# Identity and bias selector made on VectorE instead of GpSimd, in a recommender kernel

## The chip, the cores and the metric

The kernel runs on one core of a Trainium2 chip. The metric is device time in microseconds (us) of one execution; lower is better. The core's engines are TensorE (PE; its weight loads are shown as PEld), VectorE (DVE), ScalarE (ACT), GpSimd (POOL) and SyncE (SP). Each runs its own list of instructions in order, and they meet through semaphores. DMA transfers are started from SyncE, ScalarE and GpSimd.

## The reference

```python
def ref(sequence_ids, emb_table, proj_w, proj_b):   # (512, 200) ints, (12500, 512), (512, 12500), (12500,)
    valid = sequence_ids < emb_table.shape[0]
    safe_ids = jnp.where(valid, sequence_ids, 0)
    seq_emb = emb_table[safe_ids] * valid[..., None]
    denom = jnp.maximum(valid.sum(axis=1, keepdims=True), 1.0)
    user_repr = seq_emb.sum(axis=1) / denom
    return user_repr @ proj_w + proj_b               # (512, 12500), float32
```

For each of 512 users it averages the embedding rows of the valid ids, and multiplies the mean with a projection matrix. The ids are drawn between 35 and 109962 and the table has 12500 rows, so about one id in nine is valid.

## The kernel before

The users are four tiles of 128, one user a partition. VectorE turns each id into a key, 12500 minus the id, so that valid ids have positive keys, and takes the eight largest keys of every user at a time. A group of eight is a round; its ids go into `pick`. GpSimd then starts eight indirect DMAs (`gather`, L255), each of which fetches one row of the table for each of the 128 users into a slot of `rows`; a round has to wait for its picks. An invalid pick lies outside the table and its row is skipped. How many rounds a tile needs is found out on the chip.

Tile 0's first three rounds are summed by TensorE: the row of slot k is multiplied by a diagonal matrix (`make_diagonals`, L612: the identity `ident` times a weight and the user's share), and the sum arises in PSUM (L392). All other rows are added by VectorE (L583, L580). `mean` (L618, L620) finishes a tile's sum, TensorE turns it (L405, with `ident` as the other operand), and ScalarE and VectorE split it into a high and a low part (`user_hi`, `user_lo`).

The projection goes over the 12500 columns in 5 steps of 5 chunks of 500. SyncE loads a chunk of the weights into `w_raw` (five buffers), ScalarE copies it rounded to `w_hi` (L472), VectorE takes the rest into `w_lo` (`take_low`, L603), and TensorE multiplies three products (L423 to L425). The legs FIRST, SECOND, THIRD, FOURTH, FOURTH_2 and LAST go forth with tiles 0, then 0 and 1, and then 2; there the bias comes in as a matmul of its own (L420): `pick_row[:, j, :]`, a matrix with ones in row j and row 32 + j, selects chunk j's bias out of `bias_parts`, which holds its high part in partitions 0 to 4 and its low part in partitions 32 to 36 and is zero elsewhere. The legs BACK_LAST to BACK_PAIR go back for the tiles that are missing; there VectorE adds the bias (L801) from a copy in all partitions that GpSimd makes with `partition_broadcast` (L335), behind the last mean.

At the start, GpSimd's list is two iotas (L248, L249), which write ramps of whole numbers into the last weight buffer, the clearing of `bias_parts` (L251), and then the gathers. VectorE waits for the ids (L627), makes keys (L630) and the first two rounds' picks (`first_refill`: L565, L567), counts valid ids, waits for the ramps, compares the one with 0 for `ident` (L640), makes the denominator and the share, clears `acc` (L647), makes eight diagonals and, with L644 and L652, `pick_row`. SyncE starts the loads of the ids, the bias and four weight chunks; the load of the fifth, whose buffer holds the ramps, waits for `ident` and `pick_row` (L204, L205). ScalarE rounds the bias into `bias_parts` (L513) once that is cleared and then copies three weight chunks, the last two behind tile 0's `user_high`.

Of the kernel before, what the change touches and what calls it, by code (L numbers as in the profile page):

```python
# [5 lines left out]
ALU = mybir.AluOpType  # L6
ACT = mybir.ActivationFunctionType
AX = mybir.AxisListType
F32 = mybir.dt.float32
F32R = mybir.dt.float32r  # L10
I32 = mybir.dt.int32
U32 = mybir.dt.uint32

P = 128
# [3 lines left out]
LEFT, RIGHT, ALL = range(HALF), range(HALF, SLOTS), range(SLOTS)  # L18
RING = 5
LOW = 32  # L20


def build_program(nc, ids_dram, table_dram, weight_dram, bias_dram, out_dram):
# [23 lines left out]
    with ExitStack() as ctx:  # L47
        def sb(name, shape, dt):
            return ctx.enter_context(nc.sbuf_tensor(name, shape, dt))
# [4 lines left out]
        def sem(name):  # L54
            return ctx.enter_context(nc.semaphore(name))
# [28 lines left out]
        w_raw = sb("w_raw", [P, RING, depth, chunk], F32)  # L84
# [4 lines left out]
        bias_parts = sb("bias_parts", [P, steps, chunk], F32R)  # L89
        bias_flat = bias_parts[:, :, :].rearrange("p i n -> p (i n)")  # L90
        bias_raw = out_sb[:, :, :]
        pick_row = sb("pick_row", [P, RING, P], F32R)
        ident = sb("ident", [P, P], F32)
        share_diagonal = sb("share_diagonal", [P, P], F32)

        room = w_raw[:, RING - 1, :, :].rearrange("p k n -> p (k n)")
        ramp = room[:, 0:RING * P].bitcast(I32)
        pick_low = room[:, RING * P:2 * RING * P]
        ramp_sq = room[:, 2 * RING * P:(2 * RING + 1) * P].bitcast(I32)

        bias_wide = rows[:, 0, :, :].rearrange("p k n -> p (k n)")[:, 0:RING * chunk].rearrange(
            "p (j n) -> p j n", n=chunk)
# [5 lines left out]

        ids_landed = sem("ids_landed")
        bias_landed = sem("bias_landed")  # L110
        ramps_made = sem("ramps_made")
        keys_made = sem("keys_made")
        counted = sem("counted")
        count_steps = sem("count_steps")
        bias_cleared = sem("bias_cleared")
        pick_row_steps = sem("pick_row_steps")
        ident_made = sem("ident_made")
# [61 lines left out]
        def columns(leg, i, j):  # L179
            return bass.ds(i * (-RING * chunk) + (leg[3] * RING + j) * chunk, chunk)  # L180
# [15 lines left out]
        @block.sync  # L196
        def _(sp):
            sp.dma_start(ids[:, :, :], ids_dram.rearrange("(t p) s -> p t s", p=P)).then_inc(ids_landed, 16)
            sp.dma_start(bias_raw[0:RING], bias_view).then_inc(bias_landed, 16)
            sp.dma_start(bias_raw[LOW:LOW + RING], bias_view).then_inc(bias_landed, 16)  # L200

            for j in range(RING):
                if j == RING - 1:
                    sp.wait_ge(ident_made, 1)  # L204
                    sp.wait_ge(pick_row_steps, 2)  # L205
                sp.dma_start(w_raw[:, j], w_view[:, :, columns(FIRST, 0, j)]).then_inc(w_landed[j], 16)

            def load(leg, i, j):
                n = i + leg[2]
                sp.wait_ge(w_hi_ready[j], n)  # L210
                sp.wait_ge(w_lo_ready[j], n)
                sp.dma_start(w_raw[:, j], w_view[:, :, columns(leg, i, j)]).then_inc(w_landed[j], 16)  # L212

            def load_bias(leg, i, m):

                if not (isinstance(m, int) and m == 0):
                    sp.wait_ge(bias_wide_ready[RING - 1], m)
                at = columns(leg, i, 0)
                sp.dma_start(bias_row, bias_line[:, bass.ds(at.start, RING * chunk)]).then_inc(bias_row_landed, 16)


            for j in range(RING):
                load(SECOND, 0, j)
            sp.wait_ge(tiles_landed, 2)
            for j in range(RING):
                load(THIRD, 0, j)
            for j in range(RING):
                sp.wait_ge(rows_added[2], HALF + j * HALF)
                load(FOURTH, 0, j)
            for q, leg in ((2, LAST), (3, BACK_FIRST)):  # L230
                sp.wait_ge(tiles_landed, q + 1)
                for j in range(RING):
                    load(leg, 0, j)
            sp.wait_ge(mean_steps[3], 1)
            load_bias(BACK_LAST, 0, 0)
            load_bias(BACK_FIRST, 0, 1)
            for j in range(RING):
                load(BACK_FOURTH, 0, j)
            load_bias(BACK_FOURTH, 0, 2)
            with sp.Fori(0, 2) as i:  # L240
                for j in range(RING):
                    load(BACK_PAIR, i, j)
                load_bias(BACK_PAIR, i, i + 3)
# [1 line left out]

        @block.gpsimd
        def _(pool):
            pool.iota(ramp_sq, [[-1, P]], base=0, channel_multiplier=1).then_inc(ramps_made, 1)  # L248
            pool.iota(ramp.rearrange("p (j m) -> p j m", m=P), [[-1, RING], [0, P]], base=0,  # L249
                      channel_multiplier=1).then_inc(ramps_made, 1)  # L250
            pool.memset(bias_parts[:, :, :].bitcast(F32), 0.0).then_inc(bias_cleared, 1)  # L251

            def gather(q, h, slots):
                for k in slots:
                    pool.indirect_dma_start(  # L255
                        rows[:, h, k, :], None, table_dram,
                        bass.IndirectOffsetOnAxis(pick[:, q, h, k:k + 1].bitcast(U32), 0),
                        bounds_check=items - 1, oob_is_err=False).then_inc(row_landed[q][h][k], 16)
# [199 lines left out]
        def _(act):  # L458
# [52 lines left out]
            act.wait_ge(bias_landed, 32)  # L511
            for lo in (0, LOW):
                act.activation(bias_parts[lo:lo + RING], bias_raw[lo:lo + RING], ACT.Copy).then_inc(bias_rounded, 1)  # L513
# [27 lines left out]
        def _(dve):  # L541
# [80 lines left out]
            def user_low(q):  # L622
                dve.wait_ge(user_hi_ready[q], 1)
                dve.tensor_tensor(user_lo[:, q], user_ps[q % PAIR][:, :, :], user_hi[:, q].bitcast(F32), ALU.subtract  # L624
                                  ).then_inc(user_lo_ready[q], 1)

            dve.wait_ge(ids_landed, 16)  # L627

            for lot in (slice(0, 1), slice(1, tiles)):
# [6 lines left out]
            first_refill(0, 0)  # L636
            first_refill(0, 1)
            dve.tensor_reduce(count[:, :], valid, AX.X, ALU.add).then_inc(counted, 1)
            dve.wait_ge(ramps_made, 2)
            dve.tensor_scalar(ident[:, :], ramp_sq, 0.0, None, ALU.is_equal).then_inc(ident_made, 1)  # L640

            dve.wait_ge(counted, 2)
            dve.tensor_scalar(denom[:, :], count[:, :], 1.0, None, ALU.max).then_inc(count_steps, 1)
            dve.tensor_scalar(pick_low, ramp, float(LOW), None, ALU.is_equal).then_inc(pick_row_steps, 1)  # L644
            dve.wait_ge(count_steps, 1)
            dve.reciprocal(share[:, :], denom[:, :]).then_inc(count_steps, 1)
            dve.memset(acc[:, 0, :, :], 0.0).then_inc(acc_cleared, 1)  # L647
            dve.wait_ge(count_steps, 2)
            dve.wait_ge(ident_made, 1)
            make_diagonals(0)  # L650
            dve.wait_ge(pick_row_steps, 1)
            dve.scalar_tensor_tensor(out=pick_row[:, :, :].rearrange("p j m -> p (j m)"), in0=ramp, scalar=0.0,  # L652
                                     in1=pick_low, op0=ALU.is_equal, op1=ALU.add).then_inc(pick_row_steps, 1)
            dve.tensor_scalar(share_diagonal[:, :], ident[:, :], share[:, 0:1], None, ALU.mult
                              ).then_inc(share_diagonal_ready, 1)

# [38 lines left out]
            dve.wait_ge(bias_rounded, 2)  # L695
            low = slice(LOW, LOW + RING)
            dve.tensor_tensor(bias_parts[low], bias_raw[low], bias_parts[low].bitcast(F32), ALU.subtract
# [135 lines left out]
```

## Time and profile before

| | |
|---|---|
| three runs, median (lowest to highest) | 399.82 us (399.8 to 401.26) |
| the profiled execution | 399.73 us |
| its span, first to last instruction | 398.1 us |
| mean granted TensorE clock | 0.926 of full speed |
| busy: TensorE, VectorE, ScalarE, GpSimd | 325.4, 253.7, 122.3, 220.2 us |

The span is 1.6 us shorter than the execution's own time. A row of a timeline gives the start in us, the duration in us, the engine, the line of the kernel, the operation, what it writes and reads, with shapes, and how many instructions are merged in it; in brackets stands for how long the engine was idle before it and what ended the idle time. "issue" there means that the engine waited for nothing that the profile shows. The chain of waits is followed back from the last instruction of the program to what released each step. GpSimd's spans are rough.

### The profile page before, as it was taken

The page shows a single profiled execution, that of the slowest core. Times are in us where ns is not written, and L with a number is a line of the kernel's source. Part 1 is how long each engine was busy: PE and PEld are TensorE (multiplying, and loading weights), DVE is VectorE, ACT ScalarE, POOL GpSimd, SP SyncE. Part 2 cuts the span into 40 slices and gives each one's busy share as a digit, 9 for nine tenths or more (in the row PEclk, how much of TensorE's full clock was granted, in tenths as well). Part 3 has the DMA queues.
Part 4 walks back from the last instruction along what each step waited for, and adds up shares of the span by engine and source line. Part 5 has one row for each costly group of instructions (what it writes and reads, how often), then busy time and mean ns, then how long its engine had stood idle before and what let it go on. Part 6 is the DMA issues. An engine that isn't in the chain of part 4 may idle for free.

```text
span 398.1 us, 4604 instructions
## 1 busy us (share of the span) xinstructions
PE 325.4 (82%) x1475; PEld 269.9 (68%) x1475; DVE 253.7 (64%) x384; ACT 122.3 (31%) x107; POOL 220.2 (55%) x172
## 2 busy tenths in 40 slices
PE   0396545996007999999999999997599999999996
PEld 0295434874005888888888888885488888888885
DVE  4749457788756699986019984500895449867422
ACT  1720004751001455551148221130531136432100
POOL 0878878788778888883378887100771010830000
PEclk9999685999555999999999999999599999999999
DMA  7985816995209999945998563593299867971322
GB/s 227 350 285 153 301 45 208 356 320 171 54 2 346 395 398 400 388 145 155 400 405 305 165 206 104 153 395 125 88 380 402 307 219 269 396 269 75 129 77 103
DMA packets 49982, 96.25 MB, mean 242 GB/s; under 512 B 7155, under 2 KB 43557, under 8 KB 49953
## 3 DMA queue, kind: packets, MB, share of 16 engines
q1 hardware_dynamic: 24358, 46.64, 32.6%
q0 software_dynamic: 11200, 23.71, 18.0%
q10 hardware_dynamic: 14400, 25.61, 17.2%
q8 instruction: 11, 0.18, 0.2%
q14 instruction: 13, 0.11, 0.1%
HBM read 83.34 MB, written 25.60 MB: 274 GB/s over the span
## 4 chain that ended last, share of the span: by engine, by line
PE 31%; issue 26%; POOL 23%; DMA 12%; DVE 3%; POOLq 2%; SPq 2%; DVEq 0%
POOL rows L255 22%; PE out_ps L423 9%; PE out_ps L425 9%; PE out_ps L424 9%; DMA rows<-table_dram,pick 8%; PE user_ps L392 3%; DMA rows<-bias_dram 3%; SPq L212 1%; DMA ids<-ids_dram 1%; DVE w_lo L603 1%; DVE acc L583 1%; POOLq L255 1%; POOLq L190 0%; POOLq L192 0%; DVEq L192 0%
## 5 line engine op out<-in xcount | busy, mean ns | idle before, releaser
L255 POOL DMA_INDIRECT rows<-table_dram,pick x140 | 184.2, 1316 | 53.9 <-issue 52.4
L423 PE MATMUL out_ps<-w_hi,user_hi 128*128 128x500 f32 x400 | 157.9, 395 | 7.1 <-DVE w_lo L603 7.1
L425 PE MATMUL out_ps<-w_hi,user_lo 128*128 128x500 f32 x400 | 158.3, 396 | 0.0
L424 PE MATMUL out_ps<-w_lo,user_hi 128*128 128x500 f32 x400 | 157.7, 394 | 0.0
L603 DVE TENSOR_TENSOR w_lo<-w_raw,w_hi 128x2000 fp32r<-128x2000 f32 x45 | 101.3, 2254 | 21.5 <-ACT w_hi L472 20.3
L472 ACT ACTIVATE w_hi<-w_raw 128x2000 fp32r<-128x2000 f32 x45 | 84.4, 1882 | 97.1 <-PE out_ps L425 64.2
L583 DVE SCALAR_TENSOR_TENSOR acc<-rows,keep,acc 128x512 f32<-128x512 f32 x110 | 77.5, 747 | 24.3 <-DMA rows<-table_dram,pick 22.0
L423 PEld LDWEIGHTS out_ps<-w_hi,user_hi 128*128 128x128 f32 x400 | 76.9, 192 | 23.1 <-issue 7.5
L424 PEld LDWEIGHTS out_ps<-w_lo,user_hi 128*128 128x128 f32 x400 | 76.7, 192 | 16.5
L425 PEld LDWEIGHTS out_ps<-w_hi,user_lo 128*128 128x128 f32 x400 | 76.7, 192 | 15.8
L335 POOL PARTITION_BROADCAST rows<-rows x25 | 32.8, 1390 | 85.5 <-DMA rows<-bias_dram 29.1
L801 DVE TENSOR_TENSOR out_sb<-out_ps,rows 128x500 f32<-128x500 f32 x45 | 30.2, 673 | 50.7 <-PE out_ps L425 31.8
L482 ACT ACTIVATE out_sb<-out_ps 128x500 f32<-128x500 f32 x55 | 32.0, 581 | 73.3 <-PE out_ps L425 70.0
L392 PE MATMUL user_ps<-acc,rows 128*128 128x128 f32 x192 | 27.0, 305 | 12.0 <-DMA rows<-table_dram,pick 10.2
L392 PEld LDWEIGHTS user_ps<-acc,rows 128*128 128x128 f32 x192 | 25.5, 216 | 13.8 <-DMA rows<-table_dram,pick 13.8
L420 PE MATMUL out_ps<-bias_parts,pick_row 128*128 128x500 f32 x55 | 22.5, 409 | 5.7 <-issue 5.7
L476 ACT ACTIVATE user_hi<-user_ps 128x512 fp32r<-128x512 f32 x4 | 2.4, 595 | 65.1 <-PE user_ps L398 41.5
L405 PE MATMUL user_ps<-ident,acc 128*128 128x128 f32 x12 | 2.3, 326 | 23.1 <-DVE acc L620 23.1
L405 PEld LDWEIGHTS user_ps<-ident,acc 128*128 128x128 f32 x12 | 1.7, 165 | 23.8 <-DVE acc L620 23.5
L420 PEld LDWEIGHTS out_ps<-bias_parts,pick_row 128*128 128x128 f32 x55 | 10.5, 191 | 9.4 <-issue 7.5
L624 DVE TENSOR_TENSOR user_lo<-user_ps,user_hi 128x512 fp32r<-128x512 f32 x4 | 2.8, 688 | 19.9 <-ACT user_hi L476 19.9
L382 PE MATMUL count_ps<-ident,count 128*1 128x128 f32 x8 | 1.9, 415 | 13.0 <-DVE ident L640 13.0
(50 smaller groups left out, 74.1 us busy)
## 6 DMA issues: line engine op xcount, KB each, us to landing
w_raw<-weight_dram SPq DMA_DIRECT2D x45, 1000.0 KB, 8.4
logits_dram<-out_sb ACTq DMA_DIRECT2D x100, 250.0 KB, 3.8
rows<-table_dram,pick POOLq DMA_INDIRECT x140, 4.8
ids<-ids_dram SPq DMA_DIRECT2D x1, 400.0 KB, 4.1
out_sb<-bias_dram SPq DMA_DIRECT2D x2, 48.8 KB
rows<-bias_dram SPq DMA_DIRECT2D x5, 9.8 KB
```

Source lines behind the costliest of these rows:

```text
L255: pool.indirect_dma_start(rows[:, h, k, :], None, table_dram, bass.IndirectOffsetOnAxis(pick[:, q, h, k:k + 1].bitcast(U32), 0), bounds_ch ...
L335: pool.partition_broadcast(bias_wide[:, j, :], bias_row[:, j * chunk:(j + 1) * chunk]).then_inc(bias_wide_ready[j], 1)
L392: mm = pe.matmul(user_ps[0][:, k, :], rows[:, r % 2, n, k * P:(k + 1) * P], diagonals[:, n, :], start=(r == 0 and n == 0 and k == 0), stop ...
L420: pe.matmul(out_ps[b][:, :], pick_row[:, j, :], bias_flat[:, at], start=True, stop=False)
L423: pe.matmul(out_ps[b][:, :], hi, w_hi[:, j, k, :], start=(not forth and k == 0), stop=False)
L424: pe.matmul(out_ps[b][:, :], hi, w_lo[:, j, k, :], start=False, stop=False)
L425: mm = pe.matmul(out_ps[b][:, :], lo, w_hi[:, j, k, :], start=False, stop=(k == depth - 1))
L472: act.activation(w_hi[:, j], w_raw[:, j], ACT.Copy).then_inc(w_hi_ready[j], 1)
L482: act.activation(out_sb[:, b, :], out_ps[b][:, :], ACT.Copy).then_inc(out_copied[b], 1)
L583: dve.scalar_tensor_tensor(out=total, in0=row, scalar=weight, in1=total, op0=ALU.mult, op1=ALU.add).then_inc(rows_added[q], 1)
L603: dve.tensor_tensor(w_lo[:, j], w_raw[:, j], w_hi[:, j].bitcast(F32), ALU.subtract).then_inc(w_lo_ready[j], 1)
L801: dve.tensor_tensor(out_sb[:, b, :], out_ps[b][:, :], bias_wide[:, j, :], ALU.add).then_inc(out_copied[b], 1)
```

## The change

`ramp` and `place_in_quad` become small float tiles of their own. VectorE makes them ahead of its wait for the ids: `ramp[p, m] = m` by a memset of one column and seven additions, each of which doubles the width and waits for the one before; `place_in_quad` by VectorE's transpose, which works in blocks of 32 by 32, so that column 0 holds each partition's place in its group of 32. Four comparisons, one for each group of 32 partitions, make `ident`. A memset and a comparison make `pick_row`, and the clearing of `bias_parts` goes to VectorE too. GpSimd has gathers and broadcasts alone. The fifth weight chunk's load loses its two waits.

```diff
-        room = w_raw[:, RING - 1, :, :].rearrange("p k n -> p (k n)")
-        ramp = room[:, 0:RING * P].bitcast(I32)
-        pick_low = room[:, RING * P:2 * RING * P]
-        ramp_sq = room[:, 2 * RING * P:(2 * RING + 1) * P].bitcast(I32)
+        ramp = sb("ramp", [P, P], F32)
+        place_in_quad = sb("place_in_quad", [P, QUAD], F32)
...
             for j in range(RING):
-                if j == RING - 1:
-                    sp.wait_ge(ident_made, 1)
-                    sp.wait_ge(pick_row_steps, 2)
                 sp.dma_start(w_raw[:, j], w_view[:, :, columns(FIRST, 0, j)]).then_inc(w_landed[j], 16)
...
         def _(pool):
-            pool.iota(ramp_sq, [[-1, P]], base=0, channel_multiplier=1).then_inc(ramps_made, 1)
-            pool.iota(ramp.rearrange("p (j m) -> p j m", m=P), [[-1, RING], [0, P]], base=0,
-                      channel_multiplier=1).then_inc(ramps_made, 1)
-            pool.memset(bias_parts[:, :, :].bitcast(F32), 0.0).then_inc(bias_cleared, 1)
...
+            dve.memset(ramp[:, 0:1], 0.0).then_inc(ramp_steps, 1)
+            made, width = 1, 1
+            while width < P:
+                dve.wait_ge(ramp_steps, made)
+                dve.tensor_scalar(ramp[:, width:2 * width], ramp[:, 0:width], float(width), None, ALU.add
+                                  ).then_inc(ramp_steps, 1)
+                made, width = made + 1, 2 * width
+            dve.wait_ge(ramp_steps, made)
+            dve.transpose(place_in_quad[:, :], ramp[:, 0:QUAD]).then_inc(ramp_steps, 1)
+            dve.wait_ge(ramp_steps, made + 1)
+            for a in range(P // QUAD):
+                here = slice(a * QUAD, (a + 1) * QUAD)
+                ins = dve.tensor_scalar(ident[here, :], ramp[here, :], float(-a * QUAD), place_in_quad[here, 0:1],
+                                        ALU.add, ALU.is_equal)
+            ins.then_inc(ident_made, 1)
+            dve.memset(pick_row[2 * QUAD:, :, :].bitcast(F32), 0.0).then_inc(pick_row_steps, 1)
+            dve.tensor_scalar(pick_row[0:2 * QUAD], ramp[0:2 * QUAD, 0:RING].to_broadcast([2 * QUAD, RING, P]),
+                              place_in_quad[0:2 * QUAD, 0:1], None, ALU.is_equal).then_inc(pick_row_steps, 1)
+            dve.memset(bias_parts[:, :, :].bitcast(F32), 0.0).then_inc(bias_cleared, 1)
             dve.wait_ge(ids_landed, 16)
...
-            dve.wait_ge(ramps_made, 2)
-            dve.tensor_scalar(ident[:, :], ramp_sq, 0.0, None, ALU.is_equal).then_inc(ident_made, 1)
...
-            dve.tensor_scalar(pick_low, ramp, float(LOW), None, ALU.is_equal).then_inc(pick_row_steps, 1)
...
-            dve.wait_ge(pick_row_steps, 1)
-            dve.scalar_tensor_tensor(out=pick_row[:, :, :].rearrange("p j m -> p (j m)"), in0=ramp, scalar=0.0,
-                                     in1=pick_low, op0=ALU.is_equal, op1=ALU.add).then_inc(pick_row_steps, 1)
```

## Rows read from the trace of the kernel before

**Rows 1.** The page: span, and busy time of TensorE.
```profile
span 398.1 us, 4604 instructions
PE 325.4 (82%) x1475; PEld 269.9 (68%) x1475; DVE 253.7 (64%) x384; ACT 122.3 (31%) x107; POOL 220.2 (55%) x172
```

**Rows 2.** Busy time by stretch; last: granted clock, DMA share, GB/s.
```profile
0.70:9.70 9.00, 0.00 (x0) 0.00 (x0) 4.42 (x17) 1.28 (x1) 0.00 (x0) 1.00 0.84 240
98.00:123.30 25.30, 1.14 (x5) 0.77 (x5) 18.49 (x33) 1.15 (x2) 20.11 (x18) 0.55 0.25 74
123.30:275.60 152.30, 152.30 (x666) 125.97 (x666) 94.57 (x145) 56.46 (x64) 95.51 (x69) 0.99 0.79 286
275.60:283.00 7.40, 0.33 (x2) 0.02 (x1) 3.33 (x3) 1.87 (x1) 4.19 (x4) 0.66 0.09 35
283.00:288.30 5.30, 5.29 (x13) 4.28 (x14) 5.30 (x4) 3.46 (x2) 3.31 (x2) 0.51 0.35 105
288.30:398.10 109.80, 106.29 (x469) 87.68 (x467) 64.50 (x60) 30.45 (x17) 25.28 (x20) 1.00 0.64 238
```

**Rows 3.** Timeline of the first 18 us, and tile 1's last gather and turn.
```profile
0.34 0.10 POOL L825 MEMSET const-uint8-127<- 128x1 uint8 x1
...
4.88 0.65 DVE L630 TENSOR_SCALAR keys<-ids 128x200 f32<-128x200 int32 x2 [4.88 <-DMA ids<-ids_dram]
...
6.19 0.16 DVE L565 TENSOR_SCALAR first<-top 128x8 f32<-128x8 f32 x1
6.39 0.17 DVE L567 TENSOR_SCALAR pick<-first 128x8 int32<-128x8 f32 x1
...
7.00 0.37 DVE L572 MAX8 top<-keys 128x8 f32<-128x200 f32 x1
...
9.76 0.23 POOL L248 IOTA w_raw<- 128x128 int32 x1 [9.31 <-issue]
...
10.58 2.17 POOL L251 MEMSET bias_parts<- 128x2500 f32 x1
10.66 2.17 DVE L640 TENSOR_SCALAR ident<-w_raw 128x128 f32<-128x128 int32 x1 [1.20 <-POOL w_raw L249]
...
12.95 1.45 POOL L255 DMA_INDIRECT rows<-table_dram,pick  x1 [0.20 <-issue]
...
13.42 0.91 DVE L647 MEMSET acc<- 128x1024 f32 x1 [0.16 <-issue]
14.26 2.01 DVE L612 TENSOR_SCALAR acc<-ident,keep,share 128x128 f32<-128x128 f32 x8
...
16.18 0.81 DVE L652 SCALAR_TENSOR_TENSOR pick_row<-w_raw 128x640 fp32r<-128x640 int32 x1
...
18.27 4.67 PE L392 MATMUL user_ps<-acc,rows 128*128 128x128 f32 x24 [3.41 <-DMA rows<-table_dram,pick]
...
116.50 1.25 POOL L255 DMA_INDIRECT rows<-table_dram,pick  x1 [0.30 <-issue]
121.03 1.11 PE L405 MATMUL user_ps<-ident,acc 128*128 128x128 f32 x4 [23.10 <-DVE acc L620]
```

**Rows 4.** Timeline: gather 17 and its pick; tile 3's mean and turn.
```profile
28.55 0.24 DVE L555 TENSOR_SCALAR pick<-top 128x8 int32<-128x8 f32 x1
...
33.61 2.75 DVE L697 TENSOR_TENSOR bias_parts<-out_sb,bias_parts 5x2500 fp32r<-5x2500 f32 x1
34.27 2.97 POOL L255 DMA_INDIRECT rows<-table_dram,pick  x1 [0.30 <-issue]
...
254.80 0.49 DVE L620 TENSOR_SCALAR acc<-acc,share 128x512 f32<-128x512 f32 x1
...
258.77 0.60 PE L405 MATMUL user_ps<-ident,acc 128*128 128x128 f32 x4
```

**Rows 5.** The chain of waits ahead of the first broadcast (start, us, what).
```profile
273.18 5.63 issue
```

**Rows 6.** The waits: TensorE's longest in the second half.
```profile
PE out_ps L423 <- DVE w_lo L603: 7.1, 1, 7.1
```

More of the change, by code:

```diff
@@ L20 @@
 LOW = 32
+QUAD = 32
 def build_program(nc, ids_dram, table_dram, weight_dram, bias_dram, out_dram):
@@ L110, in build_program @@
         bias_landed = sem("bias_landed")
-        ramps_made = sem("ramps_made")
+        ramp_steps = sem("ramp_steps")
         keys_made = sem("keys_made")
```

## The prediction

> **What bounds the kernel now.** I read the page first, for the span and the share of each engine, then the busy time by stretch, then the chain of waits for the stretches in which TensorE stands idle, and last the first 17 us instruction by instruction, because everything that the diff touches runs there.
>
> The page says that TensorE is busy for 82% of 398.1 us [rows 1]. The other 18% are the question. By stretch [rows 2] the reader sees that TensorE is fully busy from 123.3 to 275.6 us (152.3 of 152.3 us) and nearly so from 288.3 to the end (106.3 of 109.8), and nearly idle from 98.0 to 123.3 and from 275.6 to 283.0. So what starts the long stretch at 123.3 us sets the end: whatever moves that start moves all behind it, as long as nothing in the long stretch begins to wait.
>
> That start is the turning of tile 1's mean, for which TensorE has waited 23.1 us. The mean's last addition waits for a row; that row's gather is GpSimd's 68th, started at 116.50 us [rows 3]. GpSimd's gathers follow one another from 12.95 us on with 0.30 us between them and 1.00 us or more each [rows 3, 4]. 68 gathers in 103.55 us are 1.52 us each: 1.30 us, and the longer ones. None of the 68 starts late for a pick: the one that could be tightest, the 17th at 34.27 us, has its pick written at 28.55 + 0.24 = 28.8 us, 5.5 us earlier [rows 4]. So the chain that ends at 121 us is GpSimd's queue from the first gather on, and the first gather starts at 12.95 us only because the two ramps and the clearing of the bias parts stand ahead of it on the same queue; its own picks were written at 6.39 + 0.17 = 6.56 us [rows 3].
>
> **The change, part by part.** (1) *GpSimd loses two iotas and a memset.* Their run is 9.76 to 12.75 us. Ahead of the first iota GpSimd is idle for 9.31 us and waits for nothing that the trace shows [rows 3]. The same sort of idle stretch comes once more: 5.63 us between the landed bias row and the first partition broadcast [rows 5]. The gathers have none, neither the first behind the memset nor the others. I read both stretches as the price of bringing in code for the instruction that follows them (iota; broadcast), which gathers do not need, and take it that GpSimd is free from about 0.5 us on in the new kernel. The Trainium skill says the same in its own figure: GPSIMD Engine Reference, 2.1 Instruction dispatch, tells of about 6 us with no visible instruction for the first call into freshly loaded code. The 5.63 us agree with it; by its figure some 3 of the 9.31 us would remain, which ends before any pick is ready and so leaves the sum as it is.
>
> (2) *VectorE gains 16 instructions ahead of its wait for the ids*, which until now it spends idle (4.88 us). I take its start as 0.7 us, a little behind GpSimd's constant memsets at 0.34. One memset of a column and seven additions, each waiting for the one before: a dependent instruction of 8 columns takes 0.20 us from start to start (6.19 to 6.39) and records 0.16, one that reads 200 columns records 0.37, so 1 ns a column: 8 x 0.20 + 127 x 0.001 = 1.7 us. The transpose of 32 columns is in no row; the same rows bound it at 0.2 and 0.4, and I take 0.25. Four comparisons on 32 partitions and 128 columns: L612 has eight of 128 columns in 2.01 us, 0.25 each, and a lone one comes to 0.16 + 0.12 = 0.28 plus a start; I take 0.3, so 1.2 us. The memset of 640 columns: L647 has 1024 columns in 0.84 us (13.42 to 14.26), so 0.53. The comparison of 640 columns: L652, with two inputs, has 0.81 us: I take 0.75. The memset of 2500 columns by L647's rate: 2.05 us [all rows 3]. Sum 1.7 + 0.25 + 1.2 + 0.53 + 0.75 + 2.05 = 6.5 us, so the keys start at 7.2 us, not 4.88: 2.3 us later, with 4.2 us of the 6.5 hidden under the ids' transfer. Picks: 6.56 + 2.3 = 8.9 us; first gather about 0.25 us behind them, at 9.1 us. *Gain at the head of the gather queue: 12.95 - 9.1 = 3.85 us.*
>
> For the range: if the wide memsets and the comparison run at half those times and the small ones at the low ends, the block is 4.2 us, done as the ids land, and the gain is 12.95 - 6.85 = 6.1 us. At the other end stands L640, 2.17 us for a comparison of 128 columns, which by the other rows takes 0.3: it ran beside GpSimd's memset [rows 3]. Nothing runs on GpSimd now, but a delay of its kind, and half of one more, would add 2.9 us and leave a gain of 0.9.
>
> The skill has a rule on the four comparisons (VectorE: DVE Perf Modes, Two Vector instructions with no wait between them): one that writes from another quadrant of 32 partitions than its predecessor is held until that one has finished. By it they cost some 0.35 us each and the sum is 6.7; by the free-running row it is 6.3. The difference is below what can be measured.
>
> (3) *What follows on VectorE.* All moves by 2.3 us, but the wait of 1.20 us for the ramps and the 2.17 us of L640 fall away ahead of the memset at 13.42 and of the diagonals at 14.26 [rows 3]: the first diagonal is started near 14.26 + 2.3 - 3.4 = 13.2 us. The first row landed 5.3 us behind its gather (12.95 to 18.27), so now near 14.4 us: the diagonals are not late. TensorE's 8 first slots then end some 3.8 us earlier, and with them the pick for gather 17. Even if they ended no earlier at all, that pick (28.8) would still be ahead of the 17th gather (34.27 - 3.85 = 30.4).
>
> (4) *The fifth weight chunk's load no longer waits* for identity and selector; it stood behind L652, which ends at 17.0 us, and goes out with the other four now. Its consumer is ScalarE's copy of that chunk, which stands behind tile 0's user_high in ScalarE's program, so nothing is won. It competes with the first gathers: the DMA engines are 84% busy from 0.7 to 9.7 us [rows 2]. The worst is that all five chunks, 5.1 MB, go first: at the rate of the long stretch (286 GB/s with the engines 79% busy, so 0.36 MB a us) they end 14 us behind the ids, near 19 us, the first row lands 0.8 us later than before, and the pick is there at 29.6, still ahead of 30.4. Cost: nothing.
>
> (5) *ScalarE's rounding of the bias* can start when VectorE's last memset ends, 7.2 us, not behind GpSimd's at 12.75; nobody waits for it before L697 at 33.61 us [rows 4]. Nothing.
>
> (6) *Does the head start reach the end?* From 123.3 to 275.6 us TensorE is saturated and all else hangs on it or on GpSimd, which both move. The tightest is tile 3: its mean is done at 254.80 + 0.49 and turned at 258.77, 3.5 us of slack on a chain that TensorE itself starts [rows 4]; it moves as a whole. The wait of 7.1 us near 283, with the 5.63 us before the broadcast in it [rows 5, 6], stays, as do the thirteen slow matmuls behind it (granted clock 0.51, the 1.2 GHz level, in 283.0 to 288.3) [rows 2]. Long gathers come where VectorE reads two operands: 2.97 us for the one at 34.27, beside the 2.75 us of L697 [rows 4]. Their number stays, their place shifts against the queue; I allow 1 us either way.
>
> Sum: the profiled execution took 399.73 us (span 398.1, 1.6 around it); the median of the runs is 399.82. 399.8 - 3.85 = 395.9 us.
>
> **The rivals.** *GpSimd is not free before 9.76 us.* If the 9.31 us belong to the engine's start and not to the iota, the first gather goes out at about 9.8 us: gain 3.2, 396.6 us. For it: the trace has no earlier GpSimd work of any weight. Against: four memsets ran at 0.3 us, and the stretch before the broadcast has the same look. The skill's table (GPSIMD Engine Reference, 4.1 Engine selection) gives iota to GpSimd; by it the move is a poor one, and here the two iotas' own 0.9 us against VectorE's 6.5 would bear that out if the idle stretch is not theirs.
>
> *The price moves to the broadcast.* If the first such stretch of a program costs 9.3 us and the second 5.6, the one at 273 us becomes the first: +3.7 us on a path where nothing hides it, net -0.15, 399.6 us. Against: at the start the DMA engines were 84% busy, near 280 us 9% [rows 2], which explains the difference as well.
>
> *The later stretch goes too.* If the broadcast's code were brought in at the start because nothing else is needed, the first gather would start at 9.8 us (3.2 won), the broadcasts 5.6 us earlier, and the thirteen matmuls would run at 0.23 us (106.3 / 469) and not at 0.41 (5.29 / 13), 2.4 us less: 11.2 us, 388.6. Against: in the trace the second stretch sits right before its user, behind the last gather, so it comes when needed.
>
> *Slower: the block on VectorE is much longer.* Each us of it beyond the ids' landing is a us at the first gather. At 10.4 us the gain is gone, from 12.4 us (0.77 us for each of the 16) the kernel is 2 us slower; at 1 us each it is 405.4 us. For it stands only L640; against it every other small row, 0.16 to 0.37 us.
>
> **How the numbers follow.** My forecast 0.70 (392.9 to 398.9, from gains of 0.9 to 6.1 with the 1 us of shifts); free at 9.76: 0.10; price moves: 0.07; later stretch gone: 0.04; slower: 0.04; a gain lost on the way to a wait that I do not see: 0.05. Measurement tells 0.5% (2 us). The range that holds 8 in 10 is the forecast's with the first rival in it, 392.9 to 398.9. Faster: 0.66 + 0.10 + 0.04 = 0.80, where 0.04 of the forecast is a gain under 2 us; same 0.04 + 0.07 + 0.05 = 0.16; slower 0.04.
>
> **What would show it.** Right: the first gather near 9.1 us with no idle stretch unaccounted for before it; the keys near 7.2; tile 1's mean turned near 117; TensorE gapless from 119 to 272; the broadcast still with 5.6 us of nothing ahead of it. Wrong: the first gather at 9.8 or later with its picks long ready; more than 5.63 us before the broadcast; a gather behind a pick between 20 and 90 us; a VectorE instruction of the new block over 1 us other than the last memset.

## The result, and the profile after

| | before | changed |
|---|---|---|
| runs, median (lowest to highest) | 399.81 us (396.58 to 401.26) | 389.01 us (388.58 to 389.27) |
| profiled execution: span | 398.1 us | 387.6 us |
| ratio to before | | 0.974, 95% interval 0.968 to 0.980 |

The change takes 10.8 us off. The prediction was 395.9 us, a gain of 3.9 us, and 6.9 us at its lower end of 392.9. So the sign is right and the size is not: two thirds of the gain are missing in it. A second comparison, in which both kernels ran on one chip, with six runs of the changed kernel, gave 390.28 us against 398.92, a gain of 8.6 us, ratio 0.978 (0.975 to 0.981). The gain is therefore known to about 2 us. The ratios, here and below, are worked out from the single runs and not from the medians.

The first rows to look at are those that answer to [rows 3] and [rows 4]: the timeline of the first 18 us, the pick of gather 17 and that gather, and tile 1's turn.

```profile
0.81 0.06 DVE L618 MEMSET ramp<- 128x1 f32 x1 [0.81 <-PEq L828]
0.91 1.42 DVE L622 TENSOR_SCALAR ramp<-ramp 128x1 f32<-128x1 f32 x7
...
2.36 0.21 DVE L626 STREAM_TRANSPOSE place_in_quad<-ramp 128x32 f32<-128x32 f32 x1
2.61 1.16 DVE L630 TENSOR_SCALAR ident<-ramp,place_in_quad 32x128 f32<-32x128 f32 x4
3.96 0.59 DVE L633 MEMSET pick_row<- 64x640 f32 x1 [0.19 <-issue]
4.58 0.87 DVE L634 TENSOR_SCALAR pick_row<-ramp,place_in_quad 64x640 fp32r<-64x640 f32 x1
5.92 2.14 DVE L636 MEMSET bias_parts<- 128x2500 f32 x1 [0.47 <-issue]
...
7.99 0.57 DVE L640 TENSOR_SCALAR keys<-ids 128x200 f32<-128x200 int32 x2
...
9.42 0.17 DVE L558 TENSOR_SCALAR pick<-first 128x8 int32<-128x8 f32 x1
...
10.67 1.36 POOL L246 DMA_INDIRECT rows<-table_dram,pick  x1 [10.22 <-issue]
...
13.97 1.95 DVE L603 TENSOR_SCALAR acc<-ident,keep,share 128x128 f32<-128x128 f32 x8
...
17.27 15.85 PE L383 MATMUL user_ps<-acc,rows 128*128 128x128 f32 x112 [2.79 <-DMA rows<-table_dram,pick]
...
27.53 0.17 DVE L546 TENSOR_SCALAR pick<-top 128x8 int32<-128x8 f32 x1
...
32.25 1.00 POOL L246 DMA_INDIRECT rows<-table_dram,pick  x1 [0.30 <-issue]
...
119.09 1.12 PE L396 MATMUL user_ps<-ident,acc 128*128 128x128 f32 x4 [24.16 <-DVE acc L611]
```

The first gather goes out at 10.67 us and not at 12.95: 2.3 us won. Tile 1's mean is turned at 119.09 and not at 121.03: 1.9 us of it arrive. So only 1.9 of the span's 10.5 us come from the start, and 8.6 come from behind 119 us, where the change has not touched a line. The busy time by stretch, to be read against [rows 2], shows the place:

```profile
121.30:270.70 149.40, 149.35 (x652) 123.58 (x653) 94.67 (x145) 56.47 (x64) 95.21 (x69) 0.98 0.80 291
270.70:275.60 4.90, 4.19 (x19) 3.24 (x18) 4.05 (x4) 1.88 (x1) 4.89 (x5) 1.00 0.14 55
275.60:387.60 112.00, 108.53 (x478) 89.50 (x477) 68.82 (x62) 33.91 (x18) 29.88 (x21) 1.00 0.65 239
```

TensorE's 7.1 us of waiting near 280 us [rows 6] have shrunk to 0.71 us, its clock is still granted in full there, and the thirteen matmuls at the half clock (0.51 in [rows 2]) are gone with it. GpSimd's timeline shows why; below it is TensorE's wait at that place:

```profile
270.71 7.48 POOL L326 PARTITION_BROADCAST rows<-rows  x5 [21.86 <-DMA rows<-bias_dram]
```

```profile
PE out_ps L414 <- issue: 0.7, 1, 0.7
```

The first broadcast now starts as soon as the bias row has landed. Before, 5.63 us of nothing lay between the two [rows 5]. The prediction left that stretch where it was, and it is gone. Yet the broadcast, its waits and its place in GpSimd's list are the same in both kernels.

The packed trace has records of GpSimd's sequencer that bear on this, though the views leave them out: a pair of MODIFY_POOL_CONFIG. In every one of the fifteen profiles such a pair stands right ahead of the first instruction of each kind, iota or broadcast, and nowhere else. In the changed kernel it stands at 270.58 and 270.62 us, and the broadcast starts 0.09 us behind it. So something is asked for in both kernels at the same place; what differs is whether it costs time.

### The profile page after: what moved, and what is told of

It is laid out like the page before. It is cut to its first block, busy times and chain, and to the rows that moved or that the text cites. A ratio compares the mean times of both kernels' runs of the same rounds, so it can differ in the third digit from the quotient of the medians.

```text
span 387.6 us, 4611 instructions
## 1 busy us (share of the span) xinstructions
PE 324.9 (84%) x1475; PEld 269.7 (70%) x1475; DVE 256.1 (66%) x397; ACT 122.2 (32%) x107; POOL 219.2 (57%) x169
## 4 chain that ended last, share of the span: by engine, by line
PE 70%; issue 11%; POOL 10%; DMA 4%; DVE 3%; POOLq 1%; DVEq 0%
PE out_ps L416 22%; PE out_ps L414 22%; PE out_ps L415 21%; POOL rows L246 10%; DMA rows<-table_dram,pick 4%; PE out_ps L411 3%; PE user_ps L383 2%; DVE bias_parts L636 1%; PE user_ps L396 1%; DVE acc L574 0%; POOLq L189 0%; POOLq L191 0%; DVE ramp L622 0%; POOLq L246 0%; DVE ident L630 0%
## 5 line engine op out<-in xcount | busy, mean ns | idle before, releaser
L326 POOL PARTITION_BROADCAST rows<-rows x25 | 34.8, 1475 | 75.1 <-DMA rows<-bias_dram 53.9
L383 PE MATMUL user_ps<-acc,rows 128*128 128x128 f32 x192 | 28.6, 314 | 8.6 <-DMA rows<-table_dram,pick 5.9
L383 PEld LDWEIGHTS user_ps<-acc,rows 128*128 128x128 f32 x192 | 26.8, 224 | 10.8 <-DMA rows<-table_dram,pick 8.2
L411 PEld LDWEIGHTS out_ps<-bias_parts,pick_row 128*128 128x128 f32 x55 | 10.5, 192 | 8.0 <-issue 6.1
```

What stands on the lines that cost most here:

```text
L326: pool.partition_broadcast(bias_wide[:, j, :], bias_row[:, j * chunk:(j + 1) * chunk]).then_inc(bias_wide_ready[j], 1)
L383: mm = pe.matmul(user_ps[0][:, k, :], rows[:, r % 2, n, k * P:(k + 1) * P], diagonals[:, n, :], start=(r == 0 and n == 0 and k == 0), stop ...
L411: pe.matmul(out_ps[b][:, :], pick_row[:, j, :], bias_flat[:, at], start=True, stop=False)
```

## The experiments

**What the runs have in common.** Every profile gives three times: the first gather's start, the turn of tile 1's mean, and from there to the end of the span. The first tells what the start brings, the last what happens near 275 us. A median with "(one)" behind it is a single run.

| run | first gather | tile 1 turned | from there to the end | median |
|---|---|---|---|---|
| before | 12.95 | 121.03 | 277.1 | 399.8 |
| changed | 10.67 | 119.09 | 268.5 | 389.0 |
| changed, again | 10.67 | 119.50 | 268.6 | 390.3 |
| iota last | 10.67 | 118.91 | 276.8 | 397.8 |
| iota first | 10.67 | 118.87 | 276.4 | 397.8 |
| iota first, loads held | 10.67 | 118.31 | 276.6 | 396.6 (one) |
| small broadcast first | 10.67 | 119.56 | 268.2 | 389.5 |
| small broadcast first, iota last | 10.67 | 118.17 | 269.1 | 389.0 (one) |
| before, code brought in early | 12.43 | 120.49 | 269.0 | 390.7 |
| before, no broadcasts | 7.03 | 117.08 | 266.9 | 385.7 (one) |
| the same, four runs | 7.16 | 118.12 | 267.5 | 386.7 |
| memsets on GpSimd | 8.72 | 117.46 | 268.0 | 387.4 |
| picks first | 7.14 | 115.16 | 269.2 | 387.0 |
| picks first, again | 7.15 | 117.41 | 269.3 | 386.8 |
| fifth chunk waits | 10.67 | 117.72 | 267.9 | 390.1 |

The fourth column has two levels and nothing between: 276.4 to 277.1 us and 266.9 to 269.3 us. What divides them is whether a stretch of nothing lies right ahead of the first real broadcast. "Code" below is what I take GpSimd to bring in during such a stretch; no trace shows what it is.

**An iota last.**

```diff
             with pool.Fori(1, 2) as i:
                 spread_bias(BACK_PAIR, i, i + 3, BACK_PAIR, i)
+            pool.iota(spare[:, :], [[-1, 16]], base=0, channel_multiplier=1).then_inc(spare_made, 1)
```

> The changed kernel with one iota of 16 columns, which nothing reads, as the last instruction on GpSimd, behind the last broadcast. Theory R: GpSimd keeps the code of the last instruction that needed some, into the next execution too; a kernel in which only one kind of code is needed pays nothing for it. The iota throws the broadcast's code out for the next execution, so the stretch of 5.6 us ahead of the first broadcast is back, TensorE waits about 7 us near 272 us and runs slow behind it, the first gather stays at 10.7 us, and the time is 389.0 + 8.5 = 397.5 us (395.5 to 399). Rival S: the code that a program needs first is brought in at its start, hidden ahead of the gathers; then the broadcast finds its code, no stretch comes back, and the time stays at 389.0 (388.3 to 390).

Measured: 397.79 us, ratio 0.9952 to before (0.9922 to 0.9982). GpSimd's timeline of this run, its first gather, its first broadcasts and the iota:

```profile
10.67 1.36 POOL L248 DMA_INDIRECT rows<-table_dram,pick  x1 [10.22 <-issue]
...
276.44 7.49 POOL L328 PARTITION_BROADCAST rows<-rows  x5 [27.52 <-issue]
...
373.91 0.14 POOL L367 IOTA spare<- 128x16 int32 x1 [7.12 <-issue]
```

and its chain of waits, with its wait of TensorE below:

```profile
257.75 12.61 DMA rows<-bias_dram
271.10 5.34 issue
276.44 0.83 POOL rows L328
```

```profile
PE out_ps L417 <- DVE w_lo L597: 7.0, 1, 7.0
```

The stretch is back (5.34 us), and TensorE's 7.0 us with it. The iota stands at 373.91 us, 97 us behind the broadcast that it delays. Within one execution it cannot act backwards. Theory R has the explanation that it acts on the next execution of the series that is timed: GpSimd keeps the code that it used last, beyond the end of an execution. The run bears R out.

A rival to R stays untested: a program that holds both kinds could have to bring in each kind once in every execution, whatever ran last, while a program with one kind never has to. Every run here fits that too. A program that begins and ends with the same kind and has the other in between would decide: by R its first instruction is free. Either way, in the kernels with one kind the code is there when an execution begins, and it is the mixture of iota and broadcast that costs.

This run also says what the start is worth alone, since it has the changed kernel's start and the old stretch: 1.3 us by the medians. Its ratio to before lies clear of 1, though barely; that of the next run, with the same start, does not.

**An iota first.**

```diff
         def _(pool):
+            pool.iota(spare[:, :], [[-1, 16]], base=0, channel_multiplier=1).then_inc(spare_made, 1)
```

> The changed kernel with the same iota as the first instruction on GpSimd. Nothing reads it. R: 9.3 us of nothing ahead of the iota, which ends near 10 us, and the 5.6 us ahead of the broadcast are back; the first gather goes out at 10.1 to 10.7 us, so the start loses nothing; 397 us (395.5 to 399). S: the iota's code at the start, the broadcast's later: the same stretches. What this run gives is the split: if the first gather is at 10.7 or before and the time is near 397, then the start of the kernel has nothing to do with the 8.5 us. If the iota's own stretch cost the gathers, the first gather would be past 12 us.

Measured: 397.78 us, ratio 0.9973 (0.9935 to 1.0011). Start of GpSimd's timeline:

```profile
9.00 0.36 POOL L246 IOTA spare<- 128x16 int32 x1 [8.55 <-issue]
10.67 1.36 POOL L249 DMA_INDIRECT rows<-table_dram,pick  x1 [1.31 <-issue]
```

The iota's own stretch, 8.55 us, ends ahead of the picks and costs the start nothing: the first gather is at 10.67 us, where it is without an iota. The whole price of keeping one iota of 16 columns in this kernel is paid some 267 us later, at the broadcast. R and S foresaw the same here, so this run does not choose between them.

**A small broadcast first**, behind a memset of its source.

```diff
         def _(pool):
+            pool.memset(spare_row[:, :], 0.0).then_inc(spare_made, 1)
+            pool.wait_ge(spare_made, 1)
+            pool.partition_broadcast(spare[:, :], spare_row[:, :]).then_inc(spare_made, 1)
```

> The changed kernel with a memset of 16 numbers and a broadcast of them, which nothing reads, as the first instructions on GpSimd. R: the broadcast's code is still there, so this small broadcast starts within 1 us of the memset, at about 1 us, and the time stays at 389.0 (388.3 to 390). S: the code is brought in at the start, and the small broadcast starts at 6 to 10 us; the time is then also 389 to 390, as the gathers come later anyway. The start of the small broadcast decides.

Measured: 389.49 us, ratio 0.9754 (0.9682 to 0.9826).

```profile
0.74 0.10 POOL L247 MEMSET spare_row<- 1x16 f32 x1 [0.29 <-POOLq L834]
0.98 0.29 POOL L249 PARTITION_BROADCAST spare<-spare_row  x1
```

It runs at 0.98 us. The memset ends at 0.84 us and the broadcast starts 0.14 us later: nothing is brought in at the start; the code is there. That ends rival S.

**The kernel before without broadcasts**: iota is the only instruction in it that needs code.

```diff
-                pool.wait_ge(bias_row_landed, m * 16 + 16)
...
-                    pool.partition_broadcast(bias_wide[:, j, :], bias_row[:, j * chunk:(j + 1) * chunk]
-                                             ).then_inc(bias_wide_ready[j], 1)
+                    at = columns(leg, i, j)
+                    pool.dma_start(bias_wide[:, j, :], bias_line[:, at].to_broadcast([P, chunk])
+                                   ).then_inc(bias_wide_ready[j], 16)
```

with VectorE's waits counted in 16s and SyncE's loads of the bias row left out.

> The kernel before with its 25 partition broadcasts replaced by DMAs from GpSimd that read the bias 128 times, so that iota is the only instruction that needs code. R: the first iota starts near 0.5 us, not 9.76, and the memset ends near 4 us; the first gather goes out when its picks are there, at 6.9 to 7.6 us. S: the iota keeps its 9.3 us, and the first gather stays at 12.95. The second half is another one with these DMAs and says nothing here.

> The kernel before with the broadcasts replaced by DMAs, timed: one look gave 385.7 us. The first gather is at 7.0 us, 3.6 earlier than in the changed kernel, and nothing waits near 272 us; 385.7 us (385.0 to 386.5). Iota on GpSimd costs nothing in it.

Measured: 385.73 us in a single run and 386.71 us as the median of four, 0.2 us above the range expected, ratio 0.968 (0.9622 to 0.9738). The second half is another one with these DMAs, so the total is not compared; what counts is the start. GpSimd's timeline of the second of the two:

```profile
0.85 0.22 POOL L244 IOTA w_raw<- 128x128 int32 x1 [0.40 <-POOLq L821]
1.04 0.66 POOL L245 IOTA w_raw<- 128x640 int32 x1
1.66 2.17 POOL L247 MEMSET bias_parts<- 128x2500 f32 x1
7.16 1.18 POOL L251 DMA_INDIRECT rows<-table_dram,pick  x1 [3.33 <-issue]
```

The same two iotas that stood behind 9.31 us of nothing [rows 3] start at 0.85 us. It was not iota that was dear, but iota and broadcast in one kernel; by R each throws the other's code out.

**The kernel before with the code brought in early.** The same three lines as in the small broadcast first, but in the kernel before, right behind its last gather (`rest(3)`), with the iotas and everything else left as they are.

> The kernel before, with its iotas, and with a memset of 16 numbers and a broadcast of them, which nothing reads, right behind GpSimd's last gather: the code for the broadcasts is brought in there, in the 28 us in which GpSimd has nothing to do. Theory R puts 8.5 us of the change's 10.8 down to the stretch ahead of the first broadcast and what hangs on it, so this kernel has the first gather at 12.95 us as before, no wait of TensorE near 276 us, and 399.0 - 8.5 = 390.5 us (389.3 to 392). Rival: the 8.5 us come from VectorE's or SyncE's side of the change, and this kernel stays at 399.

> The changed kernel itself, for a comparison on one chip: 389.0 us (388.5 to 389.5).

Measured on one chip: 390.66 us for this one, ratio 0.9783 (0.975 to 0.9817), and 390.28 for the changed kernel, 0.978 (0.975 to 0.981). GpSimd's timeline:

```profile
9.23 0.23 POOL L251 IOTA w_raw<- 128x128 int32 x1 [8.79 <-issue]
...
250.72 0.10 POOL L370 MEMSET spare_row<- 1x16 f32 x1
256.69 0.29 POOL L372 PARTITION_BROADCAST spare<-spare_row  x1 [5.87 <-issue]
272.62 7.50 POOL L338 PARTITION_BROADCAST rows<-rows  x5 [15.64 <-DMA rows<-bias_dram]
```

The 5.87 us are still paid, in a place where GpSimd has nothing else to do, and TensorE's longest wait near 276 us is 1.33 us. The iotas are paid as before, 8.79 us here, so the first gather goes out at 12.43 us. A memset and a broadcast of its 16 numbers, which nobody reads, bring the kernel before to within 0.4 us of the changed one, which these runs cannot tell apart: 8.3 us of gain against 8.6 in the same comparison. This is the plainest proof of where most of the gain came from. The changed kernel itself came out at 390.28 us, where 388.5 to 389.5 was expected, so a kernel's median moves by over 1 us from one comparison to another.

**The size of the stretch.** The changed kernel with an iota first and SyncE's weight loads held back for it, and the changed kernel with the small broadcast first and an iota last.

```diff
+            sp.wait_ge(spare_made, 1)
             for j in range(RING):
                 sp.dma_start(w_raw[:, j], w_view[:, :, columns(FIRST, 0, j)]).then_inc(w_landed[j], 16)
```

> The changed kernel with an iota first on GpSimd, and SyncE's weight loads held back until it is done. With the loads running, the stretch ahead of the iota was 8.55 us (9.31 in the kernel before). If the DMA traffic makes up the difference to the 5.6 us ahead of the broadcast, it is 5.3 to 6.5 us now and the iota starts near 6.3 us. If the first such stretch of an execution costs more by itself, it stays at 8.5 to 9.3 us. The time is not of interest: the weights come later.

> The changed kernel with an iota last on GpSimd, so that each execution starts without the broadcasts' code, and a memset of 16 numbers and a broadcast of them first on GpSimd, which brings it in at the start. Nothing reads either. The stretch ahead of an iota at the start was 8.6 to 9.3 us, ahead of the late iota 7.1, ahead of the broadcasts 5.6 to 5.9. If the size goes with the code, the stretch ahead of the small broadcast is 5.5 to 6.5 us, and it starts near 7 us; if a stretch at the start costs more whatever the code, it is 7 us or longer. Either way it is over before the picks, the first gather is at 10.7 us, no stretch is left near 271 us, and the time is that of the changed kernel, 389 to 390.5 us. If it were 397, the last iota would cost the end of the kernel something by itself, and the run with the iota last would have to be read anew.

Measured: one run each, 396.57 and 388.97 us. The iota's stretch without the loads, and the small broadcast's at the start:

```profile
9.06 0.30 POOL L247 IOTA spare<- 128x16 int32 x1 [8.62 <-issue]
```

```profile
9.46 0.29 POOL L250 PARTITION_BROADCAST spare<-spare_row  x1 [8.62 <-issue]
```

Both are 8.62 us, the second with the weight loads running: neither the weight loads nor the kind of code makes it. A stretch at the start of an execution costs 8.6 to 9.3 us, one later 5.3 to 5.9 (broadcast) or 7.1 (the last iota, in both runs that have it). Why the start is dearer stays open. The second run took 388.97 us, so the last iota costs nothing that shows but the stretch that comes with it, and even that is free where it lies ahead of the picks. It differs from the small broadcast first by the last iota alone, and the small broadcast starts at 9.46 us and not at 0.98.

**The start: memsets on GpSimd.** Both memsets become GpSimd's first instructions, the selector's comparison goes behind the count.

```diff
         def _(pool):
+            pool.memset(bias_parts[:, :, :].bitcast(F32), 0.0).then_inc(bias_cleared, 1)
+            pool.wait_ge(bias_cleared, 1)
+            pool.memset(pick_row[2 * QUAD:, :, :].bitcast(F32), 0.0).then_inc(pick_row_steps, 1)
```

> The changed kernel with both memsets on GpSimd, which needs no code for them, and with the selector's comparison behind the count on VectorE; ahead of the ids VectorE makes the ramp, the transpose and the identity alone. Theory: a gather that finds GpSimd's queue empty starts 1.08 us behind its pick (9.59 to 10.67 in the changed kernel), where I had charged 0.25; picks are there at 6.6 again, as before the change, so the first gather goes out at 7.6 to 7.7 us, 3.0 earlier, tile 1's mean is turned at 116 to 116.6, and the time is 386.0 us (385.2 to 387.0). Rival: the 1.08 us are VectorE's traffic at that moment, not a price of the gather; then the first gather is at 6.9. Second rival: the queue does not set the end any more; then the time stays at 389.

Measured: 387.37 us, ratio 0.9705 (0.9654 to 0.9756), above the 385.2 to 387.0 that was expected. The first gather is at 8.72 us, not at 7.6, and tile 1's mean is turned at 117.46, not at 116 to 116.6. The chain of waits shows VectorE's first additions:

```profile
0.91 0.17 DVE ramp L625
...
1.10 1.85 DVE ramp L625
...
2.98 0.66 DVE ramp L625
...
3.66 0.18 DVE ramp L625
```

The four are of one, two, four and eight columns. Those of two and four take 1.85 and 0.66 us, and each ends 0.03 us behind one of GpSimd's memsets, of 2.18 us (from 0.74) and 0.63 us (from 2.98). The one of eight, behind both, takes 0.18 us. The one of one column takes 0.17 us although it lies inside the first memset. It is the delay of L640 before the change, 2.17 us beside the same memset [rows 3]. The Trainium skill has a rule of this kind (SBUF — State Buffer, SBUF: two separate sides): VectorE, where it runs in a mode that uses two ports, and GpSimd share a pair of ports, which one holds for a whole instruction while the other waits. The 1.85 and 0.66 us agree with it; no trace here shows the mode, nor why the addition of one column was not held. From the end of the pick (7.47 + 0.17) to the gather it is 1.08 us again.

**The start: picks first.** All of it stays on VectorE, but only ramp, transpose and identity stand ahead of the ids.

```diff
             dve.tensor_reduce(count[:, :], valid, AX.X, ALU.add).then_inc(counted, 1)
+            dve.memset(pick_row[2 * QUAD:, :, :].bitcast(F32), 0.0).then_inc(pick_row_steps, 1)
+            dve.tensor_scalar(pick_row[0:2 * QUAD], ramp[0:2 * QUAD, 0:RING].to_broadcast([2 * QUAD, RING, P]),
+                              place_in_quad[0:2 * QUAD, 0:1], None, ALU.is_equal).then_inc(pick_row_steps, 1)
+            dve.memset(bias_parts[:, :, :].bitcast(F32), 0.0).then_inc(bias_cleared, 1)
```

> The changed kernel with the two memsets and the selector's comparison still on VectorE, but behind the count instead of ahead of the ids. The picks are as early as in the run with the memsets on GpSimd, so the first gather is at 7.6 to 7.7 us; share and diagonals are 3.6 us later than there, the first diagonal near 15 us, one us behind the first landed row, which GpSimd's queue does not notice; 386.0 us (385.2 to 387.5). If the diagonals matter, it is slower than that run by up to 1 us.

> The changed kernel with the memsets and the selector's comparison behind the count, once more beside the changed kernel. Its first gather was 3.5 us earlier and tile 1's mean 3.9 us earlier, so if that start sets the end it is 3.5 us faster, 385.5 us; the first time gave 387.0, between 385.1 and 389.0, so I expect 2 to 3.5 us less than the changed kernel of this comparison.

Measured: 387.00 us, ratio 0.9701 (0.9634 to 0.9769), and again 386.83, ratio 0.9687 (0.9648 to 0.9726), where the changed kernel beside it had 0.978 (0.975 to 0.981). In that comparison it is 3.5 us or 0.9% faster than the changed kernel, and the two intervals do not meet. It cannot be told from the memsets on GpSimd (0.9705). The start of the first of the two:

```profile
5.89 0.17 DVE L558 TENSOR_SCALAR pick<-first 128x8 int32<-128x8 f32 x1
...
7.14 1.36 POOL L246 DMA_INDIRECT rows<-table_dram,pick  x1 [6.69 <-issue]
```

The picks are ready at 6.06 us and the first gather again follows 1.08 us later. It is 3.5 us earlier than in the changed kernel, the turn 3.9 us in the first comparison and 2.1 in the second.

**The fifth chunk waits**: its load is held until the share's diagonal is made.

```diff
             for j in range(RING):
+                if j == RING - 1:
+                    sp.wait_ge(share_diagonal_ready, 1)
                 sp.dma_start(w_raw[:, j], w_view[:, :, columns(FIRST, 0, j)]).then_inc(w_landed[j], 16)
```

> The changed kernel with the load of the fifth weight chunk held back until the share's diagonal is made, near 16 us, which is when it went out before the change. My theory: it costs and brings nothing, 389.0 us (388.3 to 389.8). Rival: with four chunks and not five beside them the first gathers land earlier (6.3 us from issue to landing in the changed kernel), and something of it is won: 388 or less.

Measured: 390.07 us (387.25 to 391.39), ratio 0.978 (0.9735 to 0.9824), the changed kernel's own; both are a little above what was expected. No effect that can be told; four runs between 387.25 and 391.39 would not show one of a us. The trace does settle the rival: TensorE gets the first row at 17.32 us, against 17.27 with all five loads running, so four chunks beside it bring the first row no earlier than five.

## Why the prediction was wrong, point by point

**The step that failed is (6)**: the wait of 7.1 us near 283 us, with the 5.63 us before the broadcast in it, "stays, as do the thirteen slow matmuls behind it". I had read the two stretches as the price of something brought in for the instruction behind them, which the runs bear out, and then priced each by itself. The question that I did not ask is why there were two: what was there ahead of each, and who had thrown it out. By R, in the kernel before the broadcasts threw the iotas' code out, for the next execution, and the iotas the broadcasts'. With the iotas gone only one kind is left, and both stretches vanish; that much is shown without R. The second was the one on the path: 277.1 - 268.5 = 8.6 us, of which 6.4 are TensorE's wait (7.1 to 0.7) and the rest, within 0.1 us, the thirteen matmuls at 0.41 instead of 0.23 us.

**The term that was forecast**, 3.85 us from the start, was too large as well: 2.3 us at the first gather, 1.9 at the turn in one pair of profiles, and 1.3 at the end by the medians of the two runs that have the new start and the old stretch. The range does not follow from its own bounds either: gains of 0.9 and 6.1 us with 1 us either way give 392.7 to 399.9, not 392.9 to 398.9. The measured time lies outside both.

**The rivals.** "The later stretch goes too", at 388.6 us, has the number by luck and its way did not occur: the code is not brought in at the start (0.98 us for the small broadcast first), and the first gather did not wait for it. I gave it 0.04, with the argument that the second stretch comes when needed. That is so, and says nothing on whether it is needed. "The price moves to the broadcast" is refuted: the changed kernel has no stretch, and in the iota last, where the broadcast's is the first of the execution, it is 5.34 us and not 9.3. The price goes with the start of an execution, not with being first. "GpSimd is not free before 9.76 us" is refuted by the same 0.98 us. "Slower": the block took 7.2 us, not 10.4.

**(1)** GpSimd is free from the start: right. But with VectorE's block ahead of the picks this freedom brings nothing: in the iota first GpSimd is held for 8.55 us and the first gather is at 10.67 all the same.

**(2)** The block was to take 6.5 us and took 7.2 (0.81 to 7.99). Small terms held: ramp 1.5 for 1.7, transpose 0.25 as taken, comparisons 1.16 for 1.2, memsets 0.59 and 2.14 for 0.53 and 2.05. Missing were 0.19 and 0.47 us of issue ahead of the two memsets, and the selector's comparison took 0.87 for 0.75. Mis-sized was the step from pick to gather: I took 0.25 us from gathers behind others, and it is 1.08 us where GpSimd's queue is empty (9.59 to 10.67; 1.04 to 1.08 in the memsets on GpSimd, the picks first and the kernel without broadcasts). Before the change this lay under GpSimd's memset. Together 0.8 + 0.8 of the 3.85 us: 2.3 were left.

**(3), (4), (5)** Right in what they conclude. The first diagonal was started at 13.97 us, not 13.2, and the first row came later, at 17.27 and not near 14.4: it took 6.6 us from its gather, not 5.3. The pick for gather 17 was there at 27.7, 4.5 us ahead of it at 32.25. The fifth chunk made no difference that can be told.

**(6), the rest.** The start does set the turn, but not us for us: over all runs it is 107.1 to 111.0 us from the first of the 68 gathers to the turn. Of the four profiles with the first gather near 7.1 us three have the longest (110.1 to 111.0) and one has 108.0. In the picks first, 5.8 us at the gather became 5.9 and 3.6 at the turn. "I allow 1 us either way" was too little: twice that.

## What to carry to other kernels

When a profile shows an engine idle with no releaser ahead of its first instruction of a kind, look for all such stretches in the program and ask which kinds of instruction alternate: removing one kind can remove the stretch of another, far away, and in a series of executions, by theory R, the last kind of one counts for the first of the next. If both kinds are needed, put a small instruction of the second kind where the engine has nothing to do. And a latency taken from a full queue is not that of an empty one.

## What the runs showed of the hardware

A program whose GpSimd instructions of this sort are all iotas, or all broadcasts, pays nothing for the first of them in an execution: the iota starts at 0.85 us, the small broadcast at 0.98 us, 0.14 us behind its memset. A program with both pays once for each kind in every execution: 8.6 to 9.3 us at the start and 5.3 to 7.1 us later. That GpSimd keeps the code of its last such instruction across executions is the theory that foresaw the runs; the rival under the iota last is not excluded. The records place the price: MODIFY_POOL_CONFIG stands in both cases, with the broadcast 0.09 us behind it in the changed kernel and 5.6 us behind it with the iota last. What is brought in is not seen: the pages of the small broadcast first with and without the last iota, two stretches and none, show the same 11 and 13 packets in the DMA queues for instructions.

The Trainium skill's figure of about 6 us for a first call (GPSIMD Engine Reference, 2.1 Instruction dispatch) agrees with the 5.3 to 5.9 us ahead of a broadcast, and not with the late iota's 7.1 or with those at the start, where the measurements decide.

All times here are of executions in a series; no run here shows what the first one, or one behind another kernel, pays. Gathers, memsets and plain DMAs from GpSimd ran without such a stretch, and they did not make the next iota or broadcast wait.
